# Moving the projections of q, k and V within a group of steps, and the high parts of k and q to POOL

**Profiler page.** One profiled execution on the slowest core, in us unless ns is written; L12 is line 12 of the kernel. 1 busy time (PEld: TensorE's weight loads), 2 busy tenths in 40 slices (PEclk: granted clock), 3 DMA queues, 4 the chain that ended last, 5 costly groups with the idle time before them and its releaser, 6 DMA issues. The chain is left out here.

```text
span 1134.0 us, 25932 instructions
## 1 busy us (share of the span) xinstructions
PE 949.8 (84%) x9149; PEld 734.8 (65%) x9149; DVE 826.1 (73%) x1735; ACT 762.5 (67%) x1932; POOL 722.9 (64%) x451
## 2 busy tenths in 40 slices
PE   3578998888898989889898989898986588879995
PEld 1456766666676766667666767666664466558884
DVE  5767888778787867776786878787876677636663
ACT  4467887778688868777786888787874356524442
POOL 3458667667776676585677767756740286746664
PEclk9689999999899989998998999999998599879998
DMA  6785555666565555556665655566660344212220
GB/s 231 154 161 131 114 112 121 149 140 142 126 142 118 113 131 116 126 125 139 130 145 116 149 115 114 131 129 139 142 152 19 139 148 123 79 44 61 70 62 13
DMA packets 71694, 136.38 MB, mean 120 GB/s; under 512 B 13168, under 2 KB 32502, under 8 KB 71312
## 3 DMA queue, kind: packets, MB, share of 16 engines
q1 hardware_dynamic: 68048, 128.39, 50.3%
q0 software_dynamic: 3520, 6.32, 1.9%
HBM read 20.85 MB, written 11.70 MB: 29 GB/s over the span
## 5 line engine op out<-in xcount | busy, mean ns | idle before, releaser
L653 DVE TENSOR_REDUCE negmax<-ps_s 128x1 f32<-128x128 f32 (+3 forms) x512 | 236.9, 483 | 146.6 <-PE ps_s L909 144.8
L906 PE MATMUL ps_s<-stack 128*128 128x128 f32 (+3 forms) x1024 | 265.8, 362 | 67.8 <-DMA stack<-halves 56.8
L484 ACT ACTIVATE probs<-ps_s,negmax 128x128 f32<-128x128 f32 (+3 forms) x512 | 270.0, 533 | 63.8 <-DVE negmax L653 62.5
L659 DVE TENSOR_TENSOR pt_lo<-ps_pt,pt_hi 128x384 f16<-128x384 f32 (+1 forms) x384 | 228.6, 595 | 42.0 <-ACT pt_hi L492 42.0
L918 PE MATMUL ps_pt<-ident,probs 128*128 128x128 f32 x1280 | 222.5, 289 | 25.2 <-ACT probs L484 24.0
L492 ACT CAST pt_hi<-ps_pt 128x384 f16<-128x384 f32 (+1 forms) x384 | 198.9, 518 | 2.3 <-PE ps_pt L918 1.9
L906 PEld LDWEIGHTS ps_s<-stack 128*128 128x128 f32 x1024 | 149.9, 198 | 76.7 <-DMA stack<-halves 65.5
L370 POOL TENSOR_TENSOR prod<-k_half,rope 128x1024 f32<-128x1024 f32 x64 | 151.6, 2387 | 70.7 <-ACT k_half L463 70.6
L932 PEld LDWEIGHTS ps_o<-v_parts,pt_hi 128*128 128x128 f16 x2560 | 147.8, 99 | 75.0 <-DVE pt_lo L659 26.4
L932 PE MATMUL ps_o<-v_parts,pt_hi 128*128 128x64 f16 x2560 | 166.5, 194 | 13.4 <-DVE pt_lo L659 13.1
L385 POOL TENSOR_TENSOR rot<-prod 128x1024 f32<-128x1024 f32 x62 | 147.0, 2387 | 20.9 <-DVE prod L612 16.1
(11 more groups left out here) (185 smaller groups left out, 1992.6 us busy)
## 6 DMA issues: line engine op xcount, KB each, us to landing
stack<-halves SPq DMA_DIRECT2D x512, 192.0 KB, 3.9
w_raw<-w_experts_dram SPq DMA_DIRECT2D x8, 768.0 KB, 4.9
routed<-zero_row SPq DMA_DIRECT2D x1, 2515.5 KB, 20.0
rows<-routed SPq DMA_DIRECT2D x39, 64.5 KB
xn<-xn_t SPq DMA_DIRECT2D x9, 256.0 KB, 4.3
xt_all<-xt SPq DMA_DIRECT2D x9, 256.0 KB, 4.0
rope<-rope_dram SPq DMA_DIRECT2D x1, 2048.0 KB, 9.6
xt_raw<-xt_all SPq DMA_DIRECT2D x8, 256.0 KB, 4.5
```

The source lines that it names most:

```text
L484: last = nc.scalar.activation(probs[u][:, cols], ps_s[:, j % 2, cols], ACT.Exp, bias=negmax[:, par, i, h:h + 1], accum_out=rowsum[:, par, ...
L653: last = nc.vector.tensor_reduce(negmax[:, par, i, h:h + 1], ps_s[:, j % 2, cols], AX_X, ALU.max, negate=True)
L659: nc.vector.tensor_tensor(pt_lo[u][:, :, :].rearrange("p k q -> p (k q)"), ps_pt[:, j % 2, 0:len(UNITS[u]) * P], pt_hi[u][:, :, :].rearran ...
L906: nc.tensor.matmul(ps_s[:, j % 2, cols], st[:, part, q0:q0 + P], st[:, 0, 0:w], start=(cols.start == 0 and part == 1), stop=False, skip_gr ...
```

**Timings so far.**

| what | value |
|---|---|
| median of 3 executions | 1132.99 us (1131.2 to 1142.32) |
| the profiled execution: time, span | 1135.83 us, 1134.0 us |
| granted TensorE clock, mean | 0.94 |
| TensorE (PE) busy | 949.8 us (84%) |
| VectorE (DVE) busy | 826.1 us (73%) |
| ScalarE (ACT) busy | 762.5 us (67%) |
| POOL busy | 722.9 us (64%) |

**Task.**

```python
q = _rope((x @ Wq + bq).reshape(b, s, H, DQK).transpose(0, 2, 1, 3))
k = _rope(k.reshape(b, s, H, DQK).transpose(0, 2, 1, 3))      # k, v = split(x @ Wkv + bkv)
scores = jnp.einsum('bhqd,bhkd->bhqk', q, k) * (1.0 / np.sqrt(DQK))
probs = jax.nn.softmax(jnp.where(causal[None, None], scores, -jnp.inf), axis=-1)
out = jnp.einsum('bhqk,bhkd->bhqd', probs, v).transpose(0, 2, 1, 3).reshape(b, s, H * DV) @ Wo + bo
```

**Patch.** Of a group's 12 steps, Q and the two K chunks move from 8, 9 and 10 to 4, 5 and 6, V from 4 and 5 to 9 and 10, the transposition of the next sequence's x (LNT) from 6 to 3, and the router (LG) from 3 to 11. Since Q and K of the next sequence are now projected before V of this one, the split of the transposed x gets two buffers. The high parts are cast by POOL instead of ACT, except in the first group, and POOL's order in a group is new: k's high and low part, then q's rotation, high and low part, then the products for the coming group, with the two normalisations in different groups.

```diff
@@ -46,7 +46,7 @@
 
 KA, KB, QA, QB, OT0, OT1, V01, V23, WO, BACK, LNT, LN2, LG = range(13)
 
-SLOT_OF = {QB: 0, OT0: 1, OT1: 2, LG: 3, BACK: 3, V01: 4, V23: 5, LNT: 6, WO: 7, QA: 8, KA: 9, KB: 10, LN2: 11}
+SLOT_OF = {QB: 0, OT0: 1, OT1: 2, LNT: 3, BACK: 3, QA: 4, KA: 5, KB: 6, WO: 8, V01: 9, V23: 10, LN2: 11, LG: 11}
 FIRST_CHUNKS = 10
 
 
@@ -129,8 +129,8 @@
     xn2_t = sb("xn2_t", [P, QT, EMB], F32)
     xt2 = sb("xt2", [P, SEQ], F32)
     wg_s = sb("wg_s", [P, EXPERTS], F32)
-    xt_hi = sb("xt_hi", [P, SEQ], F16)
-    xt_lo = sb("xt_lo", [P, SEQ], F16)
+    xt_hi = sb("xt_hi", [P, 2, SEQ], F16)
+    xt_lo = sb("xt_lo", [P, 2, SEQ], F16)
 
     k_half = sb("k_half", [P, 2, SEQ], F32)
     qa_half = sb("qa_half", [P, SEQ], F32)
@@ -385,6 +385,14 @@
                 nc.gpsimd.tensor_tensor(rot[:, kq, :, :], prod[:, kq, 0, :, :], prod[:, kq, 1, :, :],
                                         ALU.add).then_inc(radd, 1)
 
+            def high(G, kq):
+
+                pool.wait_ge(radd, 2 * G + kq + 1)
+                if kq == 0:
+                    for h in range(GROUP):
+                        pool.wait_ge(stacked[h], 64 * G)
+                nc.gpsimd.tensor_copy(halves[:, :, kq, :], rot[:, kq, :, :]).then_inc(rhi, 1)
+
             def k_low(G):
                 pool.wait_ge(rhi, 2 * G + 1)
                 nc.gpsimd.tensor_tensor(halves[:, :, 3, :], rot[:, 0, :, :], halves[:, :, 0, :].bitcast(F32),
@@ -397,22 +405,25 @@
 
             def group_work(G, norm=None, norm2=None, next_k=True):
 
+                high(G, 0)
+                k_low(G)
                 rotate(G, 1)
-                k_low(G)
-                if norm is not None:
-                    norm_rows(norm)
+                high(G, 1)
                 q_low(G)
+                if next_k:
+                    q_first(G + 1)
                 if norm2 is not None:
                     norm2_rows(norm2)
                 if next_k:
-                    q_first(G + 1)
                     k_products(G + 1)
                     rotate(G + 1, 0)
+                if norm is not None:
+                    norm_rows(norm)
 
             def batch(b, last):
                 for hg in range(NG):
                     if not (last and hg == NG - 1):
-                        group_work(NG * b + hg + 1, b + 1 if hg == 1 and not last else None,
+                        group_work(NG * b + hg + 1, b + 1 if hg == 0 and not last else None,
                                    b if hg == 1 else None, not (last and hg == NG - 2))
 
             rstd_of(0)
@@ -439,7 +450,7 @@
             def xt_high(b, at):
                 m, bank = at
                 act.wait_ge(chunk, m + 1)
-                nc.scalar.copy(xt_hi[:, :], ps_m[:, bank, :]).then_inc(xt_h, 1)
+                nc.scalar.copy(xt_hi[:, b % 2, :], ps_m[:, bank, :]).then_inc(xt_h, 1)
 
             def xt2_copy(b, at):
                 m, bank = at
@@ -447,12 +458,9 @@
                 act.wait_ge(xt2_saved, 16 * b + 16)
                 nc.scalar.copy(xt2[:, :], ps_m[:, bank, :]).then_inc(xt2d, 1)
 
-            def high(G, kq, first):
+            def high(G, kq):
 
                 act.wait_ge(radd, 2 * G + kq + 1)
-                if not first:
-                    for h in range(GROUP):
-                        act.wait_ge(stacked[h], 64 * G)
                 nc.scalar.copy(halves[:, :, kq, :], rot[:, kq, :, :]).then_inc(rhi, 1)
 
             def k_bias(G, ab, hg, at, first):
@@ -514,11 +522,7 @@
                         if not tail:
                             for c in range(2):
                                 if t == SLOT_OF[(V01, V23)[c]]:
-                                    v_first(G, c, (hg + 1) % 2, chunk_at(b, hg, (V01, V23)[c]), False)
-                            if t == 2:
-                                high(G, 0, False)
-                            if t == 4:
-                                high(G, 1, False)
+                                    v_first(G, c, (hg + 1) % 2, chunk_at(b, hg, (V01, V23)[c], last), False)
                         if t == SLOT_OF[QA] and not (last and hg >= NG - 2):
                             q_bias(G + 1, (hg + 2) % NG, chunk_at(b, hg, QA))
                         for kind in (KA, KB):
@@ -545,10 +549,10 @@
             act.wait_ge(in_w, 96)
             nc.scalar.activation(probs[2][:, :].bitcast(BF16).rearrange("p (g m) -> p g m", m=EMB), wo_raw, ACT.Square,
                                  accum_out=w_sum[:, 1:2]).then_inc(wosum, 1)
-            high(0, 0, True)
+            high(0, 0)
             for ab in range(2):
                 k_bias(1, ab, 1, first_chunk(8 + ab), False)
-            high(0, 1, True)
+            high(0, 1)
             for k in range(3, len(w_pieces)):
                 w_high(k)
             act.wait_ge(woscaled, 1)
@@ -601,7 +605,7 @@
 
             def xt_low(b, bank):
                 dve.wait_ge(xt_h, b + 1)
-                nc.vector.tensor_tensor(xt_lo[:, :], ps_m[:, bank, :], xt_hi[:, :], ALU.subtract).then_inc(xt_l, 1)
+                nc.vector.tensor_tensor(xt_lo[:, b % 2, :], ps_m[:, bank, :], xt_hi[:, b % 2, :], ALU.subtract).then_inc(xt_l, 1)
 
             def q_products(G, ab, hg, at, first):
 
@@ -719,7 +723,7 @@
                         if not tail:
                             for c in range(2):
                                 if t == SLOT_OF[(V01, V23)[c]]:
-                                    v_low(g + 1, c, (hg + 1) % 2, chunk_at(b, hg, (V01, V23)[c])[1])
+                                    v_low(g + 1, c, (hg + 1) % 2, chunk_at(b, hg, (V01, V23)[c], last)[1])
                         for c in range(2):
                             if t == SLOT_OF[OT0 + c]:
                                 ot_low(g, c, chunk_at(b, hg, OT0 + c, last))
@@ -846,21 +850,23 @@
                 elif before == LG:
                     pe.wait_ge(lgd, b + 1)
 
-            def project_qk(kind, hg, bank):
-                split3(ps_m[:, bank, :], wqk_hi[:, hg, kind, :], wqk_lo[:, hg, kind, :], xt_hi[:, :], xt_lo[:, :]).then_inc(chunk, 1)
-
-            def project_v(c, hg, bank):
+            def project_qk(kind, hg, bank, x):
+                split3(ps_m[:, bank, :], wqk_hi[:, hg, kind, :], wqk_lo[:, hg, kind, :], xt_hi[:, x, :], xt_lo[:, x, :]).then_inc(chunk, 1)
+
+            def project_v(c, hg, bank, x):
                 for u in range(2):
                     t = 2 * c + u
-                    last = split3(ps_m[:, bank, u * GW:(u + 1) * GW], xt_hi[:, t * P:(t + 1) * P], xt_lo[:, t * P:(t + 1) * P],
+                    last = split3(ps_m[:, bank, u * GW:(u + 1) * GW], xt_hi[:, x, t * P:(t + 1) * P], xt_lo[:, x, t * P:(t + 1) * P],
                                   wv_hi[:, hg, :], wv_lo[:, hg, :])
                 last.then_inc(chunk, 1)
 
-            def project(kind, hg, bank):
+            def project(kind, G, bank):
+
+                hg, x = G % NG, G // NG % 2
                 if kind <= QB:
-                    project_qk(kind, hg, bank)
+                    project_qk(kind, hg, bank, x)
                 else:
-                    project_v(0 if kind == V01 else 1, hg, bank)
+                    project_v(0 if kind == V01 else 1, hg, bank, x)
 
             def turn_x(b, xn, ln, bank):
                 pe.wait_ge(ln, 13 * b + 13)
@@ -938,9 +944,9 @@
                 if kind in (KA, KB, QA):
                     if hg == 2:
                         pe.wait_ge(xt_l, b + 2)
-                    project(kind, (hg + 2) % NG, bank)
+                    project(kind, g + 2, bank)
                 elif kind in (QB, V01, V23):
-                    project(kind, (hg + 1) % NG, bank)
+                    project(kind, g + 1, bank)
                 elif kind in (OT0, OT1):
                     turn_o(kind - OT0, 2 * g + kind - OT0 + 1, bank)
                 elif kind == BACK:
```

**Estimate beforehand.** Attention was taken as nearly TensorE's own time plus short waits; removing 56.8 us of stack waits, with a fourth to a third returning, gave net minus 40 us: 1093 us predicted, range 1074 to 1122.

**Outcome.** The edit cost 2.9% of the run time.

The changed kernel takes 1166.69 us (median of 4, 1162.24 to 1174.9) against 1133.2 us before (median of 4, 1131.2 to 1142.32). The ratio is 1.0288, with a 95% interval of 1.0208 to 1.0367: slower by 2.9%, where I had forecast 1093 us.

A forecast was written before the change was run, and what follows sets the result against it.

The forecast's parts named there:

- What bounds attention: Attention, some 800 us: nearly TensorE's own time, about 0.89 busy, plus 56.8 us in 32 waits for stacked q and k.
- With Q and K projected four steps earlier, POOL has k rotated before the group begins: POOL in each attention group: projections about 8 us earlier, so k's rotation is done before the group starts.
- The low part of q is ready some 4 to 6 us earlier, and TensorE's wait for the stack is gone: Attention: POOL keeps pace in a 24 us group, q's low part comes earlier, and the 56.8 us wait goes.
- The price of the cast on POOL, 1.0 to 2.4 us: Each high part on POOL: estimated between ACT's 1.045 us and a same-shape pass at 2.36 us.
- Earlier projections as the source of the gain: Attention: Q and K about 8 us earlier let POOL finish sooner, removing TensorE's 56.8 us stack wait.
- the forecast for the whole change, minus 40 us: Whole kernel: minus 56.8 us, a fourth to a third returning as longer waits for exponentials and low parts; net minus 40.
- V in steps 9 and 10, x one step ahead of Q: Attention's projections: V still ahead of its use; transposed x costs at most about 1 us in 7 batches.
- The rival: VectorE slowed by a tenth by POOL's fuller queue, 25 us a group and 1150 us: Attention: POOL's copies and queue slow VectorE's same-memory operations, so VectorE sets the pace; slower was given 0.06.

**Why the prediction was wrong.**

The measured outcome is 33 us slower, 1166.69 against 1133.2 us, and its main cause is a loop through the one buffer `halves`. In every group the issues of the 16 transfers to the stacks span 13.9 us, the last lands 3.2 us later, only then may k's high part be written, and the new order on POOL puts q's rotation (2.4 us) behind that wait: cast, subtraction, rotation, cast, subtraction, 9.4 us in series before the next transfers. The sum, 26.5 us, is what the trace shows between the starts of these transfers in two groups (26.69 us on average, 25.58 before). In the two profiled executions the last group's transfers start 26.5 us later than before, and the executions differ by 26.4 us. Which line costs the time is shown by a pair of runs with all casts on ACT, alike but for the place of this rotation: 1102.69 us with it ahead of k's subtraction, 1175.86 us with it behind. With two buffers `halves` and all else as in the changed kernel it took 1041.01 us.

- *What bounds attention.* I read it as TensorE's own time with a short wait on top that the change would remove. Its waits for the stack were 56.8 us; they became 85.8. Once the loop was cut by a second buffer it was indeed near TensorE's own pace: 22.4 us a group, with TensorE busy for 96% of the stretch from 160 to 700 us, against 89% before.
- *With Q and K projected four steps earlier, POOL has k rotated before the group begins.* True: POOL waits no more for the projections (102.1 and 54.5 us before), and k is rotated well before its cast.
- *The low part of q is ready some 4 to 6 us earlier, and TensorE's wait for the stack is gone.* This is the step that failed. I added up POOL's work against a group of 24 us (16.5 plus 2 to 5, so that it keeps pace; the mean was in fact 25.58) and asked only when its inputs arrive, not when its output buffer comes free. The cast waits for the last transfer of the group before, and POOL, early, only waited there: 182.8 us. TensorE's wait for the stack grew to 85.8 us. Having less to wait for upstream could not shorten the loop, while moving the rotation behind its wait lengthened it. The signs were there before: the code makes the cast wait for the transfers (`stacked[h]`), and ACT's cast stood 11.1 us for them.
- *The price of the cast on POOL, 1.0 to 2.4 us.* Measured 1.04 us, the same as on ACT. It is not the cause: with the casts put back on ACT and the new order kept, the kernel took 1175.86 us.
- *Earlier projections as the source of the gain.* Shown only in part. The new places of projections and normalisations, with casts and order as before, gave 1102.69 us, 3.1% faster, and TensorE's waits for the stack fell to 31.2 us. But 12 of the 14 groups in which most of that gain lies are those that ran the normalisations or came right after; before, one normalisation stood between k's and q's low part. The prediction had no term for that, and no run moved the projections by themselves. That the forecast for the whole change, minus 40 us, lies near the minus 32 of this part is therefore luck. With the order and the casts on POOL changed alone the kernel took 1169.66 us, 35 us more than before; with the new places beside it the loss was 33 us.
- *V in steps 9 and 10, x one step ahead of Q.* V wasn't late: TensorE never waited for it. For the transposed x it waited 6.0 us, 7 times, up to 0.9 us in each of 7 sequences, as sized.
- *The rival: VectorE slowed by a tenth by POOL's fuller queue, 25 us a group and 1150 us.* The time did end on the slow side, but not by this: VectorE's maxima took 482 ns on average against 483, its low parts 593 against 595. Nor does its sum hold: VectorE busy for 77% of 25.58 us is 19.7 us a group, a tenth more 21.7, and 25 us would have been shorter than the groups before. I had given being slower 0.06 because I looked for a slower engine, not for a longer loop.

What stays open: how much of the 33 us is the clock (below; TensorE's busy time grew by 5.5 us), what the earlier projections gain without the normalisations, and whether the 13.9 us of a group's transfers are set by issuing or by moving the data. None of these was tried.

**What to carry to other kernels.**

Before an engine's order is changed, list what each write waits for on the side of its buffer, not only its inputs, and add up the loop: last reader done, then all that stands in the writer's queue until the readers may start again. Work that needs neither the buffer nor its contents (here one addition) belongs ahead of that wait, as long as its own inputs are there, and a second buffer removes the loop: it turned a loss of 33 us into a gain of 92 us over the kernel before (1133.2 minus 1041.01). The Trainium skill, "Trainium Kernel Development and Optimization", section "Best Practices", asks for double buffering to overlap transfers with computing; the runs here agree: 1041.01 us with the second buffer against 1166.69 us without it, with the same work.

**What the runs showed that I had not expected.**

- After a stall of 4 us TensorE also ran slower. The changed kernel around its wait of 4.22 us before 414.04 (stretch, length, busy us and instructions of TensorE, its weight loads, VectorE, ACT, POOL, then granted clock, DMA share, GB/s):

```profile
406.00:410.00 4.00, 3.82 (x42) 2.46 (x40) 3.24 (x6) 3.50 (x12) 4.00 (x2) 1.00 0.14 29
410.00:414.00 4.00, 0.00 (x0) 0.00 (x0) 0.31 (x1) 0.37 (x1) 3.52 (x5) 0.89 1.03 221
414.00:418.00 4.00, 3.96 (x26) 3.50 (x27) 1.64 (x4) 1.19 (x4) 4.00 (x3) 0.50 0.92 209
418.00:422.00 4.00, 4.00 (x42) 3.08 (x42) 2.46 (x6) 2.54 (x8) 3.36 (x2) 0.76 0.98 204
```

  With TensorE idle from 410 to 414 us, the clock granted in the next four was 0.50, the lower level of 1.2 GHz, and a product of V's projection took 0.42 us where it took 0.27 in a group with a short stall (1.34 us). Over the stretch from 160 to 860 us these products, now behind the stall, took 330 to 334 ns against 278 before; those of Q and K, now away from it, 379 against 397 to 400. So the stall cost more than its length.
- A pass of POOL over 1024 elements a partition takes 1.04 us with one input (the cast) and 2.37 us with two. Before the change I had only the bounds.
- The issues of one group's 16 transfers span 13.9 us, more than half of the loop, though each transfer lands a median of 3.9 us after its issue. In the group shown the first four issues took 0.55 to 0.69 us each, the later ones 0.60 to 1.30, and the longest of the whole run took 2.03. With the DMA engines 0.99 busy at 215 GB/s in the same stretch, the queue of the issues and the engines were both full.
